# Expert products of a routed feed-forward layer: the sixth tile in two groups of the array, token quarters in pairs, four banks throughout

## The chip, the cores and the metric

The kernel runs on one core of a Trainium2 chip. The number that counts is the device time of one execution in microseconds. The core has a matrix engine (TensorE, "PE" in the profile, with its weight loads as "PEld"), VectorE ("DVE"), ScalarE ("ACT"), GpSimd ("POOL") and SyncE ("SP"), which run side by side and wait for each other by semaphores. Matrix products are written to a memory of 128 partitions by eight banks of 512 float32 columns each (`ps` in the program).

## The reference

One layer on 4096 tokens of width 256, in float32. The first half is a linear attention with a residual and a norm. The second half, which the change touches, sends 512 tokens to each of eight experts:

```python
def _L0_ffn_ref(x, Wr, br, W_up, b_up, W_down, b_down):
    E = 8; GS = 2; F = int(256 * 4 * (2.0 / 3.0))     # F = 682
    logits = xf @ Wr + br
    Sm = softmax(logits)
    G_t, idx_t = jax.lax.top_k(Sm.T, n_tok // E)      # 512 tokens for each expert
    tokens = xf[idx]
    mid = silu(einsum('keh,ehf->kef', tokens, W_up[group]) + b_up[group])
    out = einsum('kef,efh->keh', mid, W_down) + b_down
    y = zeros.at[idx].add(G[..., None] * out)
```

The result goes through a residual and a norm once more.

## The kernel before

The program is written by hand for each engine, one queue of instructions each, with semaphores between them. Attention, the first norm and the routing logits come first; then a search of the 512th largest probability for experts 0 to 3 (the "first half"), and then the eight experts in order. The same search for experts 4 to 7 runs in small steps inside experts 0 and 1, and the selection from it in expert 2.

An expert `e` on TensorE (`expert(e)`, L777 on) is, in this order:

1. The first product ("up"). F = 682 hidden columns are FT = 6 tiles, five of 128 and a sixth of FR = 42. A tile is two float32 matmuls (c = 0, 1) of 512 tokens, written into bank `f % 2` (L785). In the trace each float32 matmul is two records with a weight load each, so a tile is four records. ScalarE takes each tile out with bias and Silu into `mid` (L1360) and raises `s_mid`.
2. The token lists of expert e+2 (L757, 32 small bf16 matmuls), then `turn(e + 1)`: eight transposes of the gathered tokens of the next expert into banks 2 and 3 (L772), which ScalarE copies out.
3. The second product ("down", L816). The 512 tokens are KT = 4 quarters j of 128. A quarter is six matmuls of 256 columns, the sixth over 43 rows: 42 hidden rows and a row of ones that brings in the bias. That is twelve records. At the end of a quarter `s_dmm` rises, and VectorE multiplies it by the gate into `yb` (L1190) and raises `s_y`. Experts below LATE = 6 use banks 4 and 5 in turn, the last two use 4, 5, 2, 3 (`down_bank`).

In experts 0 and 1 the search of the second half runs between these. VectorE's `guess(r)` makes seven candidates and seven counts (L1120, L1124); TensorE's `count_second(r)` sums them over partitions in one small bf16 matmul (L744) that waits for `s_cnt2`; VectorE's `settle(r)` takes the result (L1131, L1134). Two rounds fall in the up stage (after tiles 3 and 5) and two in the down stage (after quarters 1 and 3). VectorE's order in the down stage is: `yb` of quarter 0, guess, `yb` of quarter 1, settle, and the same again for quarters 2 and 3.

After `yb` of an expert GpSimd adds the rows into `ysum` by an indirect DMA (L1465). After expert 5's adds `ysum` is read back (L566, L1490), and the last norm is made on VectorE, GpSimd and ScalarE (L1376) while TensorE computes experts 6 and 7. SyncE loads `wup_s` (one for two experts) and `wdn_s` (one for each expert, L526 and L528) and stores the output.

Of the kernel before, what the change touches and what calls it, by code (L numbers as in the profile page):

```python
# [27 lines left out]
P = 128  # L28
ALU = mybir.AluOpType
ACT = mybir.ActivationFunctionType  # L30
# [6 lines left out]
D = 256  # L37
C = D // P
# [4 lines left out]
BLK = TB * P  # L43
NT = N // P
NB = NT // TB
E = 8
GS = 2
G = E // GS
F = int(D * 4 * (2.0 / 3.0))
FT = -(-F // P)  # L50
FR = F - (FT - 1) * P
KSEL = N // E
KT = KSEL // P
EPS = 1e-5
# [7 lines left out]
LATE = E - GS  # L62
# [36 lines left out]
def constants():  # L99
# [18 lines left out]
    sign = [1.0] * (CAND + 1) + [-1.0]  # L118
    steps = sign + [KSEL - 0.5] * (CAND - 1) + [2.0 * KSEL - N - 1.0]
    for base, bits in ((0, BITS - 16), (1, 16)):  # L120
# [10 lines left out]
def build(nc, x, xt, xtq, wqkv, bq, bv, wp, wpn, cols, rows, wr, wup, bup, wdn, cst, steps, out):  # L131
    with ExitStack() as ctx:
        def sb(name, shape, dt=F32):
            return ctx.enter_context(nc.sbuf_tensor(name, shape, dt))

        def sem(name):
            return ctx.enter_context(nc.semaphore(name))
# [4 lines left out]
        ps = ctx.enter_context(nc.psum_tensor("ps", [P, 8, 512], F32))  # L142
# [20 lines left out]
        bup_s = sb("bup_s", [P, G, FT])  # L163
# [81 lines left out]
        dead = ht_all[:].rearrange("p c n -> p (c n)")  # L245
        mid = dead[:, 0:FT * KSEL].rearrange("p (f k) -> p f k", f=FT)
        hot = dead[:, FT * KSEL:FT * KSEL + NT * P // 2].bitcast(BF16).rearrange("p (k s) -> p k s", s=NT)
        iotas = sb("iotas", [P, P, NT], BF16)
# [5 lines left out]
        gate = sb("gate", [P, E, KT])  # L254
        wup_s = sb("wup_s", [P, C, F])
        wdn_s = sb("wdn_s", [P, FT, D])
        xg = sb("xg", [P, 2, KT, ROW])
        xgt = sb("xgt", [P, C, KSEL])
        yb = sb("yb", [P, KT, D])
# [97 lines left out]
        s_wdn = sem("s_wdn")  # L357
# [9 lines left out]
        s_xt = sem("s_xt")  # L367
        s_umm = sem("s_umm")
        s_mid = sem("s_mid")
        s_midone = sem("s_midone")  # L370
        s_dmm = sem("s_dmm")
        s_y = sem("s_y")
# [56 lines left out]

        def down_bank(e, j):  # L430

            return (4, 5, 2, 3)[j] if e >= LATE else 4 + j % 2

        def stand(eng, semaphore, value):

# [43 lines left out]
        def _(sp):  # L479
# [44 lines left out]
            def load_down(e):  # L524
                full = (FT - 1) * P
                sp.dma_start(wdn_s[:, 0:FT - 1, :],  # L526
                             wdn[e, 0:full, :].rearrange("(f p) d -> p f d", p=P)).then_inc(s_wdn, 16)
                sp.dma_start(wdn_s[0:FR + 1, FT - 1, :], wdn[e, full:F + 1, :]).then_inc(s_wdn, 16)  # L528

            load_up(0)  # L530
            load_down(0)
# [54 lines left out]
        def _(pe):  # L586
# [55 lines left out]
            for c in range(C):  # L642
                mm = pe.transpose(ps[0:1, 5, c * P:(c + 1) * P], kh[:, c, D:D + 1], ident)
# [4 lines left out]
            for c in range(C):  # L648
                half = slice(c * P, (c + 1) * P)
                for h in range(C):  # L650
                    pe.matmul(ps[:, 6, half], kht[:, h, half], wqkv_s[:, h, W_V + c * P:W_V + (c + 1) * P],
                              start=(h == 0), stop=False)
                mm = pe.matmul(ps[:, 6, half], k1row[:, half], bv_s[:, half], start=False, stop=True)
# [6 lines left out]
            for c in range(C):  # L660
                for h in range(C):
                    mm = pe.matmul(ps[:, 7, (4 + c) * E:(5 + c) * E], wpn_s[:, h, c * P:(c + 1) * P], cw[:, h, 0, :],
                                   start=(h == 0), stop=(h == C - 1))
# [77 lines left out]
            def count_second(r):  # L741

                pe.wait_ge(s_cnt2, r + 1)
                pe.matmul(ps[:, 7, 0:CAND2], same[:], cnt2[:], start=True, stop=True).then_inc(s_tot2, 1)  # L744
# [16 lines left out]
            def turn(e):  # L761

                if e:

                    pe.wait_ge(s_gat[e % 2], 16 * KT * (e // 2 + e % 2))
                for k in range(KT):
                    if e == 0:
                        if k == KT // 2:
                            warm(1, BLK // 2)
                        pe.wait_ge(s_first[k], 16)  # L770
                    for c in range(C):
                        mm = pe.transpose(ps[:, 2 + c, k * P:(k + 1) * P], xg[:, e % 2, k, c * P:(c + 1) * P], ident)  # L772
                mm.then_inc(s_xtmm, 1)

            def expert(e):
                last = e == E - 1
                pe.wait_ge(s_xt, C * e + C)  # L777
                if e % GS == 0:
                    pe.wait_ge(s_wup, 16 * (e // GS) + 16)
                for f in range(FT):  # L780
                    width = P if f < FT - 1 else FR

                    pe.wait_ge(s_mid, e * FT + (f + 1))
                    for c in range(C):
                        mm = pe.matmul(ps[0:width, f % 2, :], wup_s[:, c, f * P:f * P + width], xgt[:, c, :],  # L785
                                       start=(c == 0), stop=(c == C - 1))
                    mm.then_inc(s_umm, 1)
                    if e == 0 and f == 1:
                        count_second(1)
                    if e < 2 and f in (3, FT - 1):  # L790
                        count_second(2 + 4 * e + f // 4)
                    if e == 2 and f == 1:
                        totals_of(1)
                    if e == 2 and f == 3:
                        places_of(1)
                if e + 2 < E and e != 2:
                    lists(e + 2)
                if not last:
                    turn(e + 1)
                pe.wait_ge(s_wdn, 32 * e + 32)  # L800
                for j in range(KT):
                    bank = down_bank(e, j)
                    if last:

                        pe.wait_ge(s_y, LATE * KT + (j + 3))
                    elif e < LATE or j < 2:

                        pe.wait_ge(s_y, e * KT + (j + 1))
                    else:

                        pe.wait_ge(s_xt, C * E)
                    for f in range(FT):
                        rows_ = P if f < FT - 1 else FR + 1
                        if j == 0:
                            pe.wait_ge(s_mid, e * FT + (f + 3))
                        mm = pe.matmul(ps[:, bank, 0:D], mid[0:rows_, f, j * P:(j + 1) * P], wdn_s[0:rows_, f, :],  # L816
                                       start=(f == 0), stop=(f == FT - 1))
                    mm.then_inc(s_dmm, 1)
                    if e < 2 and j % 2:
                        count_second(4 + 4 * e + j // 2)  # L820
                    if e == 2 and j == 0:
                        lists(4)

            def warm(count, width):
# [17 lines left out]
        def _(dve):  # L842
# [45 lines left out]
            for part in range(1, PARTS):  # L888
                at = slice(32 * part, 32 * part + 32)
# [117 lines left out]
            dve.wait_ge(s_soft, 1)  # L1007
            dve.tensor_tensor(shifted[:], lg[:], mx[:].unsqueeze(2).to_broadcast(wide), ALU.subtract).then_inc(s_soft, 1)

            dve.memset(mid[0:64, FT - 1, :], 1.0).then_inc(s_midone, 1)  # L1010
            dve.wait_ge(s_exp, 1)
            dve.tensor_reduce(sm[:], lg[:], AX.X, ALU.add).then_inc(s_soft, 1)
            dve.wait_ge(s_soft, 3)
# [38 lines left out]
            for r in range(HIGH):  # L1052
                at = cand[:] if r else start_of(0)
# [16 lines left out]
            for r in range(HIGH, ROUNDS):  # L1070
                at = cand[:] if r > HIGH else start_of(HIGH + 1)
# [3 lines left out]
            def choose(h, values, level_):  # L1075
# [11 lines left out]
                dve.wait_ge(s_pick, done + 4)  # L1087
                dve.tensor_scalar(ends[:, 3:4], ends[:, 0:1], -1.0, float(KSEL), ALU.mult, ALU.add).then_inc(s_pick, 1)
                dve.wait_ge(s_pick, done + 5)
# [79 lines left out]
            def expert(e):  # L1169
                if e == 2:  # L1170
                    dve.wait_ge(s_thr2, ROUNDS2 + 1)
                    choose(1, sv2[:], thr2[:, 0:1])
                    gates(e + 1)
                    spread(e + 2)
                else:
                    if e:
                        spread(e + 2)
                    if e < 2:
                        for r in range(2 + 4 * e, 4 + 4 * e):
                            guess(r)  # L1180
                            settle(r)
                    numbers(e + 2)
                    gates(e + 1)

                dve.wait_ge(s_ybfree, e + 2)
                for j in range(KT):
                    if e < 2 and j % 2:
                        guess(4 + 4 * e + j // 2)
                    dve.wait_ge(s_dmm, KT * e + (j + 1))
                    dve.tensor_scalar(yb[:, j, :], ps[:, 4 + j % 2, 0:D], gate[:, e, j:j + 1], None, ALU.mult).then_inc(s_y, 1)  # L1190
                    if e == 2 and j == 0:
                        numbers(e + 2)
                    if e < 2 and j % 2:
                        settle(4 + 4 * e + j // 2)
# [81 lines left out]
        def _(act):  # L1276
# [58 lines left out]
            for r in range(ROUNDS):  # L1335
                if r in (0, HIGH):
                    now = S_ROUND + 2 * LANES * (0 if r == 0 else HIGH + 1) + LANES
                    at = stp[:, now:now + LANES]
                else:
                    at = cand[:]  # L1340
# [14 lines left out]
                    act.copy(xgt[:, c, :], ps[:, 2 + c, :]).then_inc(s_xt, 1)  # L1355

            def up(e, f):
                width = P if f < FT - 1 else FR
                act.wait_ge(s_umm, FT * e + (f + 1))
                act.activation(mid[0:width, f, :], ps[0:width, f % 2, :], ACT.Silu,  # L1360
                               bias=bup_s[0:width, e // GS, f:f + 1]).then_inc(s_mid, 1)

            def expert(e):
                for f in range(FT):
# [203 lines left out]
```

## Time and profile before

| | |
|---|---|
| median of 3 runs | 437.6 us (437.48 to 438.69) |
| the profiled execution | 435.77 us, of which the span in the trace is 434.0 us |
| TensorE busy | 366.4 us, 84% of the span |
| VectorE, ScalarE, GpSimd busy | 235.1, 147.7, 165.4 us |
| mean granted TensorE clock | 0.925 of full |
| the down products (L816) | 384 records, 95.4 us busy |
| the up products (L785) | 192 records, 88.0 us busy |

A busy share is an average over stages. The chain of waits tells which engine sets the time in which stage. The times of the rows are microseconds from the start of the span; the profiled execution is 1.8 us below the median of the three runs.

### The profile page before, as it was taken

To read this page: it belongs to the slowest core of one execution; us is meant where nothing else is said; L and a number is where in the kernel's file an instruction comes from. 1 tells how busy PE (TensorE), PEld (TensorE's weight loads), DVE (VectorE), ACT (ScalarE), POOL (GpSimd) and SP (SyncE) were. 2 spreads that over 40 slices of the span, in tenths; PEclk is the share of its full clock that TensorE was granted. 3 is DMA by queue.
4 is the path that set the end of the run, shared out by engine and by line. 5 is a ranking of instruction groups with operands and counts; after the bars stand their busy time and mean duration, and the time that the engine had idled before them with its cause. 6 is when DMAs were issued, how large, how long until landed. Compare 5 with 4: busy or idle time off the path is not lost.

```text
span 434.0 us, 5612 instructions
## 1 busy us (share of the span) xinstructions
PE 366.4 (84%) x1639; PEld 241.8 (56%) x1639; DVE 235.1 (54%) x885; ACT 147.7 (34%) x350; POOL 165.4 (38%) x250
## 2 busy tenths in 40 slices
PE   5999999899997980114899999999999999999930
PEld 4788886567775650003438566474756657464620
DVE  2555553787888888878663736513130311059450
ACT  1433332444685885330031120403112030347600
POOL 0310043001567884001703542436344243564853
PEclk9999999999999995555699999999999999999985
DMA  8945544500132554900301452515433272689641
GB/s 270 302 137 171 168 145 147 178 0 2 49 123 100 194 170 148 11 0 2 87 12 52 88 116 63 76 51 109 120 84 48 53 138 69 113 280 373 219 163 48
DMA packets 49630, 50.75 MB, mean 117 GB/s; under 512 B 12137, under 2 KB 42562, under 8 KB 49602
## 3 DMA queue, kind: packets, MB, share of 16 engines
q1 hardware_dynamic: 43650, 40.32, 31.6%
q0 software_dynamic: 5952, 10.10, 11.6%
q8 instruction: 13, 0.21, 0.2%
q14 instruction: 15, 0.12, 0.1%
HBM read 32.97 MB, written 17.43 MB: 116 GB/s over the span
## 4 chain that ended last, share of the span: by engine, by line
PE 62%; DVE 12%; POOL 11%; issue 6%; DMA 4%; ACT 1%; POOLq 0%; SPq 0%; DVEq 0%; ACTq 0%
PE ps L816 16%; PE ps L785 15%; PE ps L615 7%; PE ps L623 6%; PE ps L599 6%; PE ps L757 3%; PE ps L693 3%; POOL rstd L1412 3%; DVE qexp L1031 2%; PE ps L706 2%; PE ps L772 1%; DMA out<-h_all 1%; DMA heads<-ysum,idx 1%; POOL ysum L1465 1%; POOL xg L1458 1%
## 5 line engine op out<-in xcount | busy, mean ns | idle before, releaser
L816 PE MATMUL ps<-wdn_s,ht_all 128*128 128x256 f32 (+1 forms) x384 | 95.4, 394 | 0.0
L785 PE MATMUL ps<-xgt,wup_s 128*128 128x512 f32 (+1 forms) x192 | 88.0, 610 | 0.1
L816 PEld LDWEIGHTS ps<-wdn_s,ht_all 128*128 128x128 f32 (+1 forms) x384 | 67.7, 189 | 25.0 <-issue 18.4
L1360 ACT ACTIVATE ht_all<-ps,bup_s 128x512 f32<-128x512 f32 (+1 forms) x48 | 33.0, 687 | 122.6 <-PE ps L785 122.6
L1458 POOL DMA_INDIRECT xg<-table,idx x32 | 32.4, 1013 | 89.8 <-DVE idx L1158 46.4
L785 PEld LDWEIGHTS ps<-xgt,wup_s 128*128 128x128 f32 (+1 forms) x192 | 33.3, 182 | 48.0 <-issue 48.0
L1465 POOL DMA_INDIRECT ysum<-yb,idx x24 | 40.6, 1693 | 46.5 <-DVE yb L1190 41.0
L1190 DVE TENSOR_SCALAR yb<-ps,gate 128x256 f32<-128x256 f32 x24 | 11.6, 484 | 55.7 <-PE ps L816 55.7
L599 PE MATMUL ps<-wqkv_s,heads 128*128 128x264 f32 x128 | 33.8, 413 | 5.9 <-DMA heads<-xt 5.2
L706 PE MATMUL ps<-wp_s,turned 128*128 128x264 f32 x128 | 33.7, 385 | 0.0
L599 PEld LDWEIGHTS ps<-wqkv_s,heads 128*128 128x128 f32 x128 | 26.1, 205 | 11.0 <-issue 6.2
L615 PE MATMUL ps<-h_all,heads 128*128 128x258 f32 (+1 forms) x128 | 30.5, 382 | 0.0
L623 PE MATMUL ps<-ht_all,wqkv_s 128*128 128x512 f32 x64 | 30.2, 593 | 0.0
L615 PEld LDWEIGHTS ps<-h_all,heads 128*128 128x128 f32 x128 | 24.1, 190 | 4.4 <-DVE heads L864 0.8
L1412 POOL TENSOR_TENSOR rstd<-ve,cs 128x2 f32<-128x2 f32 (+1 forms) x34 | 26.0, 765 | 0.2
L693 PEld LDWEIGHTS ps<-kvk,qt 128*128 128x128 f32 x128 | 18.4, 190 | 11.4 <-issue 6.2
L1284 ACT ACTIVATE heads<-heads 128x512 f32<-128x512 f32 x16 | 10.1, 629 | 40.0 <-DVE heads L856 40.0
L706 PEld LDWEIGHTS ps<-wp_s,turned 128*128 128x128 f32 x128 | 21.8, 189 | 2.3
L693 PE MATMUL ps<-kvk,qt 128*128 128x136 f32 x128 | 19.7, 284 | 3.3 <-DVE qt L906 2.1
L1407 POOL TENSOR_TENSOR ve<-mv,cs 128x2 f32<-128x2 f32 (+1 forms) x34 | 8.0, 235 | 37.3 <-ACT z L1308 34.3
L1315 ACT ACTIVATE x<-us,shift,rstd 128x256 f32<-128x256 f32 x32 | 19.5, 611 | 4.5 <-POOL shift L1417 4.5
L757 PEld LDWEIGHTS ps<-pay,ht_all 128*128 128x128 bf16 x256 | 16.5, 167 | 7.8 <-DVE ht_all L1150 4.8
(191 smaller groups left out, 526.4 us busy)
## 6 DMA issues: line engine op xcount, KB each, us to landing
wdn_s<-wdn SPq DMA_DIRECT2D x8, 640.0 KB
heads<-xt SPq DMA_DIRECT2D x8, 512.0 KB, 3.8
h_all<-x SPq DMA_DIRECT2D x8, 512.0 KB, 5.1
ht_all<-xtq SPq DMA_DIRECT2D x8, 512.0 KB, 3.6
table<-x SPq DMA_DIRECT2D x32, 128.0 KB, 1.7
ysum<-x SPq DMA_DIRECT2D x32, 128.0 KB, 1.8
h_all<-ysum SPq DMA_DIRECT2D x8, 512.0 KB, 8.7
out<-h_all SPq DMA_DIRECT2D x8, 512.0 KB, 5.2
```

The costliest lines, as they stand in the source:

```text
L599: mm = pe.matmul(ps[:, bank + u, 0:D + E], ht_ring[:, j // 2, c, at:at + P], wqkv_s[:, c, D:W_V], start=(c == 0), stop=(c == C - 1))
L615: mm = pe.matmul(ps[:, 2 + c, 0:HC], key[:, back % 4, u, c * P:(c + 1) * P], h_all[:, bass.ds(i * 8 + (2 * back + u), 1), :].rearrange("p ...
L623: mm = pe.matmul(ps[:, m, :], wqkv_s[:, c, m * P:(m + 1) * P], ht_all[:, c, bass.ds(n * BLK, BLK)], start=(c == 0), stop=(c == C - 1))
L693: mm = pe.matmul(ps[:, 2 + t % 2, c * (P + HH):(c + 1) * (P + HH)], qt[:, c, t * P:(t + 1) * P], kvk[:, c, :], start=True, stop=True)
L706: mm = pe.matmul(bank, turned[:, (t - 1) % TB, c, :], wp_s[:, c, :], start=False, stop=(c == C - 1))
L757: mm = pe.matmul(ps[:, 6, 0:2 * KT], hot[:, :, s], pay[:, s].rearrange("p w k -> p (w k)"), start=(s == 0), stop=(s == NT - 1))
L785: mm = pe.matmul(ps[0:width, f % 2, :], wup_s[:, c, f * P:f * P + width], xgt[:, c, :], start=(c == 0), stop=(c == C - 1))
L816: mm = pe.matmul(ps[:, bank, 0:D], mid[0:rows_, f, j * P:(j + 1) * P], wdn_s[0:rows_, f, :], start=(f == 0), stop=(f == FT - 1))
L1360: act.activation(mid[0:width, f, :], ps[0:width, f % 2, :], ACT.Silu, bias=bup_s[0:width, e // GS, f:f + 1]).then_inc(s_mid, 1)
L1412: pool.tensor_tensor(rstd[:, tile, first:last], ve[:, t, first:last], cs[:, C_HALF:C_HALF + last - first], ALU.pow).then_inc(s_rs, 1)
L1458: pool.indirect_dma_start(out=xg[:, e % 2, j, :], out_offset=None, in_=table[:, :], in_offset=bass.IndirectOffsetOnAxis(ap=idx[:, e, j:j + ...
L1465: pool.indirect_dma_start(out=ysum[:, :], out_offset=bass.IndirectOffsetOnAxis(ap=idx[:, e, j:j + 1], axis=0), in_=yb[:, j, :], in_offset= ...
```

## The change

The sixth tile no longer takes the array alone. In the up product its 42 columns are computed twice side by side, in the lower and the upper half of the array's columns (`tile_position=(0, 0)` and `(0, 64)`), each for half of the tokens: quarters 0 and 2 land in partitions 0 to 41, quarters 1 and 3 in partitions 64 to 105, in columns 0 to 255 of the bank. ScalarE takes them out with two activations instead of one. In the down product two quarters form a pair: first the five full tiles of both, then the sixth tile of one from rows 0 to 42 and of the other from rows 64 to 106 (`tile_position=(0, 0)` and `(64, 0)`), each in its own bank. For that the last 43 rows of `wdn_s` are loaded twice, the biases of the sixth tile stand twice, and the ones are set in all 128 partitions of columns 0 to 255. All experts use banks 4, 5, 2, 3; `turn(e + 1)` therefore waits for the `yb` of the expert before, and the second pair waits until ScalarE has copied the turned tokens out. The small matmul of the search follows a pair, as it followed a second quarter, and in expert 2 the lists of expert 4 follow the first pair instead of quarter 0.

```diff
         def down_bank(e, j):
-            return (4, 5, 2, 3)[j] if e >= LATE else 4 + j % 2
+            return (4, 5, 2, 3)[j]
...
-                sp.dma_start(wdn_s[0:FR + 1, FT - 1, :], wdn[e, full:F + 1, :]).then_inc(s_wdn, 16)
+                for side in range(2):
+                    sp.dma_start(wdn_s[side * SIDE:side * SIDE + FR + 1, FT - 1, :], wdn[e, full:F + 1, :]).then_inc(s_wdn, 16)
...
+                        if f < FT - 1:
+                            mm = pe.matmul(ps[:, f % 2, :], wup_s[:, c, f * P:(f + 1) * P], xgt[:, c, :],
+                                           start=(c == 0), stop=(c == C - 1))
+                        else:
+                            for side in range(2):
+                                at = side * SIDE
+                                mm = pe.matmul(ps[at:at + FR, f % 2, 0:HALVES].rearrange("p (a k) -> p a k", a=2),
+                                               wup_s[:, c, f * P:F],
+                                               xgt[:, c, :].rearrange("p (a b k) -> p b a k", a=2, b=2)[:, side],
+                                               start=(c == 0), stop=(c == C - 1), tile_position=(0, at))
...
+                pe.wait_ge(s_wdn, 48 * e + 48)
+                for pair in range(KT // 2):
+                    for j in (2 * pair, 2 * pair + 1):
+                        if e:
+                            pe.wait_ge(s_y, (e - 1) * KT + (j + 3))
+                        if pair and not last:
+                            pe.wait_ge(s_xt, C * (e + 2))
+                        for f in range(FT - 1):
+                            if j == 0:
+                                pe.wait_ge(s_mid, e * FT + (f + 3))
+                            pe.matmul(ps[:, down_bank(e, j), 0:D], mid[:, f, j * P:(j + 1) * P], wdn_s[:, f, :],
+                                      start=(f == 0), stop=False)
+                    if pair == 0:
+                        pe.wait_ge(s_mid, e * FT + (FT + 2))
+                    for side in range(2):
+                        at = slice(side * SIDE, side * SIDE + FR + 1)
+                        pe.matmul(ps[:, down_bank(e, 2 * pair + side), 0:D], mid[at, FT - 1, pair * P:(pair + 1) * P], wdn_s[at, FT - 1, :],
+                                  start=False, stop=True, tile_position=(side * SIDE, 0)).then_inc(s_dmm, 1)
+                    if e < 2:
+                        count_second(4 + 4 * e + pair)
...
-            dve.memset(mid[0:64, FT - 1, :], 1.0).then_inc(s_midone, 1)
+            dve.memset(mid[:, FT - 1, 0:HALVES], 1.0).then_inc(s_midone, 1)
...
+                    for side in range(2):
+                        at = slice(side * SIDE, side * SIDE + FR)
+                        last = act.activation(mid[at, f, 0:HALVES], ps[at, f % 2, 0:HALVES], ACT.Silu, bias=bup_s[at, e // GS, f:f + 1])
+                    last.then_inc(s_mid, 1)
```

How TensorE's queue reads in the down stage of expert 1, first before the change (`same` and `cnt` are the operands of the search's small matmul, `ht_all` holds `mid`):

```order
L816 MATMUL ps<-wdn_s,ht_all 128x256 [waits s_mid,s_y,s_wdn]
L816 MATMUL ps<-wdn_s,ht_all 128x256 [waits s_mid] x5
L816 MATMUL ps<-wdn_s,ht_all 128x256 [waits s_y]
L816 MATMUL ps<-wdn_s,ht_all 128x256 x5
L744 MATMUL ps<-cnt,same 128x7 [waits s_cnt2]
```

And the same stretch of TensorE's queue now:

```order
L825 MATMUL ps<-wdn_s,ht_all 128x256 [waits s_mid,s_y,s_wdn]
L825 MATMUL ps<-wdn_s,ht_all 128x256 [waits s_mid] x4
L825 MATMUL ps<-wdn_s,ht_all 128x256 [waits s_y]
L825 MATMUL ps<-wdn_s,ht_all 128x256 x4
L831 MATMUL ps<-wdn_s,ht_all 128x256 [waits s_mid]
L831 MATMUL ps<-wdn_s,ht_all 128x256
L747 MATMUL ps<-cnt,same 128x7 [waits s_cnt2]
```

Quarter 0 was complete after its own six matmuls; it is now complete after the first of the two L831, behind the ten full ones of both quarters. L747 still stands right behind the second of them.

VectorE's queue in the down stage of expert 0, before the change (L1190 is `yb`, L1120 and L1124 are the guess, L1131 and L1134 settle it):

```order
L1190 TENSOR_SCALAR yb<-ps,gate 128x256 [waits s_dmm,s_ybfree]
L1120 TENSOR_TENSOR cand<-thr,stp 128x7 [waits s_thr2]
L1124 TENSOR_SCALAR junk,cnt<-sv,cand 128x128 [waits s_cand2]
L1124 TENSOR_SCALAR junk,cnt<-sv,cand 128x128 x6
L1190 TENSOR_SCALAR yb<-ps,gate 128x256 [waits s_dmm]
L1131 SCALAR_TENSOR_TENSOR thr<-ps,cand 128x7 [waits s_tot2]
```

And now:

```order
L1204 TENSOR_SCALAR yb<-ps,gate 128x256 [waits s_dmm,s_ybfree]
L1134 TENSOR_TENSOR cand<-thr,stp 128x7 [waits s_thr2]
L1138 TENSOR_SCALAR junk,cnt<-sv,cand 128x128 [waits s_cand2]
L1138 TENSOR_SCALAR junk,cnt<-sv,cand 128x128 x6
L1204 TENSOR_SCALAR yb<-ps,gate 128x256 [waits s_dmm]
L1145 SCALAR_TENSOR_TENSOR thr<-ps,cand 128x7 [waits s_tot2]
```

Nothing moved here but the line numbers: the guess still stands behind the `yb` of the pair's first quarter.

## Rows read from the trace of the kernel before

**Rows 1.** The page: TensorE's busy share and granted clock in 40 slices.

```profile
PE   5999999899997980114899999999999999999930
...
PEclk9999999999999995555699999999999999999985
```

**Rows 2.** The chain that ended last (start, length, what), expert 3 and after expert 5.

```profile
293.75 10.62 PE ps L785 x24
304.37 2.08 PE ps L757 x32
306.45 0.93 PE ps L772 x8
307.38 11.73 PE ps L816 x48
...
369.85 0.50 DVE yb L1190
...
370.61 1.62 POOL ysum L1465
```

**Rows 3.** Timeline of weight loads, expert 1's down stage (start, length, count, idle before).

```profile
264.48 0.29 PEld L816 LDWEIGHTS ps<-wdn_s,ht_all 43*128 43x128 f32 x2 [0.33 <-issue]
265.10 2.02 PEld L816 LDWEIGHTS ps<-wdn_s,ht_all 128*128 128x128 f32 x10 [0.33 <-issue]
267.46 0.29 PEld L816 LDWEIGHTS ps<-wdn_s,ht_all 43*128 43x128 f32 x2 [0.33 <-issue]
```

**Rows 4.** Timeline of weight loads, sixth tile of expert 3's up stage.

```profile
302.45 0.15 PEld L785 LDWEIGHTS ps<-xgt,wup_s 128*42 128x42 f32 x2 [0.76 <-issue]
302.92 0.12 PEld L785 LDWEIGHTS ps<-xgt,wup_s 128*42 128x42 f32 x1 [0.31 <-issue]
```

**Rows 5.** Timeline of ScalarE in expert 7's up stage: two tiles taken out.

```profile
395.14 0.69 ACT L1360 ACTIVATE ht_all<-ps,bup_s 128x512 f32<-128x512 f32 x1 [1.46 <-PE ps L785]
...
396.86 0.69 ACT L1360 ACTIVATE ht_all<-ps,bup_s 128x512 f32<-128x512 f32 x1 [0.54 <-PE ps L785]
```

**Rows 6.** Timeline of TensorE, expert 0's down stage.

```profile
230.75 5.93 PE L816 MATMUL ps<-wdn_s,ht_all 128*128 128x256 f32 x24
236.61 0.18 PE L744 MATMUL ps<-cnt,same 128*128 128x7 bf16 x1
236.65 6.01 PE L816 MATMUL ps<-wdn_s,ht_all 128*128 128x256 f32 x24
242.60 0.18 PE L744 MATMUL ps<-cnt,same 128*128 128x7 bf16 x1
```

**Rows 7.** Timeline of VectorE beside Rows 6: quarter 0, end of the guess, quarter 1.

```profile
233.81 0.48 DVE L1190 TENSOR_SCALAR yb<-ps,gate 128x256 f32<-128x256 f32 x1 [3.35 <-PE ps L816]
...
236.27 0.09 DVE L1124 DVE_READ_ACCUMULATOR junk<-sv,cand 128x1 bf16 x1
236.72 0.48 DVE L1190 TENSOR_SCALAR yb<-ps,gate 128x256 f32<-128x256 f32 x1 [0.36 <-PE ps L816]
```

**Rows 8.** Timeline of VectorE, the settle after expert 1's sixth up tile.

```profile
253.57 0.17 DVE L1131 SCALAR_TENSOR_TENSOR thr<-ps,cand 128x7 f32<-128x7 f32 x1 [1.20 <-PE ps L744]
```

**Rows 9.** Timeline of ScalarE in the tail: expert 7's sixth tile between rows of the norm.

```profile
404.70 0.67 ACT L1360 ACTIVATE ht_all<-ps,bup_s 42x512 f32<-42x512 f32 x1
405.27 3.54 ACT L1376 ACTIVATE h_all<-h_all,heads 128x256 f32<-128x256 f32 x7
```

**Rows 10.** Timeline of SyncE: the second load of wdn_s for expert 2.

```profile
268.60 0.39 SPq L528 DMA_DIRECT2D wdn_s<-wdn  x1
```

**Rows 11.** Table by stretch: PE, PEld, DVE, ACT, POOL busy, granted clock, DMA share.

```profile
80.50:82.50 2.00, 0.00 (x0) 0.00 (x0) 1.93 (x10) 0.00 (x0) 0.00 (x0) 1.00 0.95 330
...
162.50:164.40 1.90, 0.00 (x0) 0.00 (x0) 1.71 (x6) 1.18 (x5) 1.76 (x6) 0.99 0.41 139
164.50:170.00 5.50, 0.00 (x0) 0.00 (x0) 4.69 (x14) 2.10 (x4) 3.56 (x12) 0.50 0.56 187
212.30:219.00 6.70, 5.70 (x11) 2.83 (x11) 4.90 (x22) 1.17 (x3) 3.12 (x4) 0.50 0.33 91
```

More of the change, by code:

```diff
@@ L51 @@
 FR = F - (FT - 1) * P
+SIDE = P // 2
+HALVES = BLK // 2
 KSEL = N // E
@@ L780, in expert @@
                 for f in range(FT):
-                    width = P if f < FT - 1 else FR
                     pe.wait_ge(s_mid, e * FT + (f + 1))
                     for c in range(C):
-                        mm = pe.matmul(ps[0:width, f % 2, :], wup_s[:, c, f * P:f * P + width], xgt[:, c, :],
-                                       start=(c == 0), stop=(c == C - 1))
+                        if f < FT - 1:
[8 more added lines that the diff above has]
+                                               start=(c == 0), stop=(c == C - 1), tile_position=(0, at))
                     mm.then_inc(s_umm, 1)
@@ L798, in expert @@
                 if not last:
+                    if e:
+                        pe.wait_ge(s_y, e * KT + 2)
                     turn(e + 1)
[L800 to L821, printed above, removed]
+                pe.wait_ge(s_wdn, 48 * e + 48)
@@ new lines, in expert @@
+                for pair in range(KT // 2):
+                    for j in (2 * pair, 2 * pair + 1):
+                        if e:
+                            pe.wait_ge(s_y, (e - 1) * KT + (j + 3))
[14 more added lines that the diff above has]
+                        count_second(4 + 4 * e + pair)
+                    if e == 2 and pair == 0:
@@ L1189, in expert @@
                     dve.wait_ge(s_dmm, KT * e + (j + 1))
-                    dve.tensor_scalar(yb[:, j, :], ps[:, 4 + j % 2, 0:D], gate[:, e, j:j + 1], None, ALU.mult).then_inc(s_y, 1)
-                    if e == 2 and j == 0:
+                    dve.tensor_scalar(yb[:, j, :], ps[:, down_bank(e, j), 0:D], gate[:, e, j:j + 1], None, ALU.mult).then_inc(s_y, 1)
+                    if e == 2 and j == 1:
                         numbers(e + 2)
@@ L1357, in up @@
             def up(e, f):
-                width = P if f < FT - 1 else FR
                 act.wait_ge(s_umm, FT * e + (f + 1))
-                act.activation(mid[0:width, f, :], ps[0:width, f % 2, :], ACT.Silu,
-                               bias=bup_s[0:width, e // GS, f:f + 1]).then_inc(s_mid, 1)
+                if f < FT - 1:
+                    act.activation(mid[:, f, :], ps[:, f % 2, :], ACT.Silu, bias=bup_s[:, e // GS, f:f + 1]).then_inc(s_mid, 1)
+                else:
+                    for side in range(2):
+                        at = slice(side * SIDE, side * SIDE + FR)
+                        last = act.activation(mid[at, f, 0:HALVES], ps[at, f % 2, 0:HALVES], ACT.Silu, bias=bup_s[at, e // GS, f:f + 1])
+                    last.then_inc(s_mid, 1)
             def expert(e):
@@ L1534 @@
     bup[:, :F] = L0_ffn_b_up
+    bup[:, (FT - 1) * P + SIDE:(FT - 1) * P + SIDE + FR] = L0_ffn_b_up[:, (FT - 1) * P:]
     cst, steps = constants()
```

## The prediction

> **What bounds the kernel now.** I read the page's slices first: TensorE is nine tenths busy or more, at the full 2.4 GHz level, from about 220 us almost to the end [rows 1]. The chain of waits then says which of that work sets the time. Through the experts it is TensorE alone: expert 3 is 10.62 + 2.08 + 0.93 + 11.73 = 25.36 us with no wait between them, and experts 2, 4 and 5 have no other engine in it either [rows 2]. At 369.8 the chain leaves TensorE: the last `yb` of expert 5, GpSimd's adds into `ysum`, the read back, the norms and the stores. Experts 6 and 7 compute beside that. So a microsecond that TensorE saves in experts 0 to 5 counts in full, and what it saves in 6 and 7 counts for nothing. The other half of the reading is VectorE's search in experts 0 and 1, which lies beside TensorE with little room.
>
> **Switching into and out of the sixth tile.** Ten loads of full weights run for 2.02 us; taking off the last load (0.19) and the short first step (0.29 - 0.19 = 0.10) leaves eight steps of 0.216 us. That is the pace of a 256 wide record. Two sixth tiles of the down stage start 2.98 us apart, and in between lie twelve records, 12 x 0.216 = 2.59 [rows 3]. The 0.39 left over are two switches, one into the 43 row form and one out of it, 0.195 us each; the load behind each is not drawn ahead (0.33 idle before it). Before, an expert switches eight times in its down stage; with pairs four times. That saves 0.78 us per expert, 3.1 us for experts 2 to 5. Experts 0 and 1 are counted below. The up stage goes in and out once, before and after.
>
> The Trainium skill, in TensorEngine Tiling (Array Packing), Key Properties, says that changing the tiling mode, and not just the tile, drains the engine. The trace agrees that something like it is paid, 0.195 us each; no row shows the step from one tile to the other within a mode. By that rule the step costs nothing and the sum stands as it is; without the rule it could be that of rival 5.
>
> **Overlap of the two groups.** No row shows two groups of the array at work at once, so the gain is bounded. In program order the pair's four records are A1 A2 (first quarter) and B1 B2 (second). Lower bound: no overlap, 4 x 0.216 = 0.86 us, gain 0. Upper bound: A beside B throughout, two steps, gain 0.43. I take the way the rows show loads to go: a load starts when the record before it starts, and its record can run 0.10 us later (the step between the two loads of a switch) [rows 3]. Then B1 starts 0.10 after A2 instead of 0.216, gain 0.11 per pair, 0.22 per expert, 0.9 us for experts 2 to 5. For the up stage a tile now takes 396.86 - 395.14 = 1.72 us for four records of 512 [rows 5]. After the change it is eight records of 256, A1 A2 B1 B2 twice, 1.73 us without overlap. A 42 column load is ready after 0.15 - 0.12 = 0.03 us [rows 4], so at the three places where the group changes a record starts 0.03 instead of 0.216 after the one before: 3 x 0.186 = 0.56, and the tile takes 1.17. Gain 0.55 per expert, 3.3 us over six. The bounds here are 0 and 0.86 per expert, 0 and 5.2 in all.
>
> **The search in experts 0 and 1.** This is the term against the change. Before, `yb` of quarter 0 starts at 233.81, the guess ends at 236.27 + 0.09 = 236.36, and TensorE reaches the small matmul that waits for it at 236.61: the guess is hidden by quarter 1 with 0.25 us to spare [rows 6, 7]. After the change quarter 0 is complete only behind the ten full matmuls of both quarters, and VectorE's queue has the guess behind its `yb`. TensorE's queue has the small matmul right behind the pair, and behind it the second pair or the next expert. From the start of a pair to the first `yb` it is 233.81 - 230.75 = 3.06 now, and ten more records of 0.216 make 5.22. From there to the end of the guess it is 236.36 - 233.81 = 2.55, and an allowance of 0.05 for the signal. TensorE so reaches the small matmul at 5.22 + 2.55 + 0.05 = 7.82 and goes on at about 7.9, having stood idle some 2.6 us. Two quarters with their small matmul take 5.94 now (5.90 and, to 242.60 + 0.03, 5.98) [rows 6]. Each pair of experts 0 and 1 is 1.98 us longer: four of them, +7.9 us. What these pairs save in switches and overlap is inside the 7.9, since VectorE now sets their end. The guesses in the up stage are not in the way: VectorE had been idle 1.20 us before the settle behind the sixth tile [rows 8], more than the 0.55 that the tile shrinks.
>
> **The tail.** Expert 7's sixth activation stands in ScalarE's queue ahead of the rows of the norm, on the chain: it takes 405.27 - 404.70 = 0.57 us of the queue. Two of 256 columns take what the rows beside them take, 3.54 us for seven with the last at its full length, about 0.49 each: 0.98, +0.4 us [rows 9]. At the end of expert 5 the two last quarters are complete close together, so the last `yb` queues behind the other: +0.1. In the other experts the second activation has the transposes and the ten full matmuls ahead of its reader.
>
> **Edits taken at nothing.** The third DMA of `wdn_s` costs 0.39 us of SyncE's queue [rows 10] and 43 KB; nothing on TensorE waits for `wdn_s`, which has the next up stage, lists and turn (some 13 us) to arrive. The two loads ahead of the output stores push the next store by 0.4 us, but later stores wait for ScalarE anyway; uncovered it would be 0.4. The wait of `turn(e + 1)` asks for a `yb` that was made 10 us earlier. The second pair waits for ScalarE's copies, which take about 1.1 us and have over 4 us of full matmuls before them. Expert 2's lists come later by under 3 us and are needed by expert 3's turn, over 15 us on.
>
> **The sum.** -3.1 (switches) - 0.9 (down overlap) - 3.3 (up overlap) + 7.9 (guess) + 0.4 + 0.1 (tail) = +1.1 us. On the profiled execution, 435.77, that is 436.9; that execution is 1.8 us below the median of the three runs, so against the median I forecast 437.6 + 1.1 = **438.7 us**.
>
> **Rivals.**
> 1. *Loads run further ahead.* If a load of the free group is made before A2 starts, B1 starts with A2: each change of group gains a full 0.216. Down 0.43 per expert (1.7 in all), up 0.64 (3.8), the last `yb` +0.2, sum -3.1 - 1.7 - 3.8 + 7.9 + 0.4 + 0.2 = -0.1: 437.5 us. For it: nothing in the rows forbids it. Against it: each load shown starts with the record before. The Trainium skill, TensorE: Matmul & The Clock Gate, Part 3 (The mechanism), says it: a load for another row group is pulled ahead of matmuls in flight, and starts lie about 4 ns apart. No row here shows it. 0.15.
> 2. *No overlap.* Float32 records of two groups run one after another. -3.1 + 7.9 + 0.4 and about 0.1 for the up tile: +5.3, 442.9 us. For it: in every row shown one record follows another, even where forms change. 0.25.
> 3. *The clock falls in a stall.* TensorE stood still from 80.5 to 82.5 and kept 1.00; after it stopped at 162.5 the clock was at 0.50, its 1.2 GHz level, from 164.5 on [rows 11]. The four stalls of 2.6 us are a little longer than the one and much shorter than the other. The one short stretch at that level, 212.3 to 219.0, is 6.7 us [rows 11]; work of that length at half speed costs half of it, 3.4 us, and a stretch half as long 1.7: 440.4 to 442.1 us with one fall, more with several. It decides from a stall in which the level falls at all. 0.18.
> 4. *Four records in two steps*, the upper bounds: -3.1 - 3.4 - 5.2 + 7.9 + 0.4 = -3.4, 434.2 us. It needs A1 and B1 side by side although A2 stands between them. 0.07.
> 5. *Each step from group to group pays a switch* of 0.195 us, without overlap: three in each up stage and two in each down stage, 6 x 0.59 + 4 x 0.39 = 5.1 on top of rival 2: 448.0 us. 0.07.
>
> **How the numbers follow.** The forecast has 0.28, the rivals 0.15, 0.25, 0.18, 0.07 and 0.07. A measurement of this kernel can tell about 0.3%, 1.3 us, from no change: 436.3 to 438.9. The forecast lies near that upper edge, so I give 0.17 of its chance to "same" and 0.11 to "slower"; rival 1 is "same" but for 0.02. Faster 0.09 (rival 4 and that 0.02), same 0.30, slower 0.61. The range leaves out rival 4 below and rival 5 with the several falls above: 437.0 to 444.5.
>
> **What would show it.** The waits by engine should show TensorE's small matmul of the search (L747) waiting for VectorE's guess four times by about 2.6 us in experts 0 and 1; if it doesn't, the largest term is wrong. The chain should read about 23.8 us for expert 3 instead of 25.36 (23.5 with rival 1, 24.6 with rival 2). The four records of a pair should take about 0.75 us and the sixth up tile about 1.2. The table by stretch should show 1.00 through 219 to 380; anything lower is rival 3. The prediction is wrong above all if overlap is much better or absent.

## The result, and the profile after

| | before | after |
|---|---|---|
| median | 437.6 us | 442.0 us (440.04 to 443.27, 7 runs) |
| ratio to before | | 1.0091, 95% interval 1.0065 to 1.0116 |
| profiled execution, its span | 435.77, 434.0 us | 440.04, 438.2 us |
| mean granted TensorE clock | 0.925 | 0.915 |

The change makes the kernel 0.9% slower, 4.0 us by the ratio and 4.4 by the medians. The profiled execution, from which the rows come, is the fastest of the seven. All runs from which ratios are taken were fast ones; of those below one was slow (439.19 us, groups without pairs). The forecast was 438.7 us in a range of 437.0 to 444.5, with slower as the likeliest side at 0.61. The page's two TensorE rows of the changed kernel, in 40 slices of the span, stand against [rows 1]:

```profile
PE   4789999899997991114897797799999999998730
...
PEclk9999999999999997555699899899999999999885
```

Busy is no longer nine tenths in four of the slices 22 to 26 (experts 0 and 1), and the clock has dents in slices where it had none. The table of TensorE's waits (who for whom, us in total, times, longest) tells where the lost busy time lies:

```profile
PE ps L747 <- DVE junk L1138: 10.7, 4, 2.7
...
PE ps L825 <- DMA wdn_s<-wdn: 3.6, 1, 3.6
```

L747 is the small matmul of the search, L1138 VectorE's guess. There are four waits of 2.64 to 2.71 us, where there was none. In TensorE's timeline of expert 0's down stage, against [rows 6], they are the idle time ahead of L747 (the wait for `wdn_s` lies in expert 7, beside the chain):

```profile
231.55 4.48 PE L825 MATMUL ps<-wdn_s,ht_all 128*128 128x256 f32 x20
235.96 0.70 PE L831 MATMUL ps<-wdn_s,ht_all 43*128 43x256 f32 x4
239.37 0.18 PE L747 MATMUL ps<-cnt,same 128*128 128x7 bf16 x1 [2.71 <-DVE junk L1138]
239.41 6.25 PE L825 MATMUL ps<-wdn_s,ht_all 128*128 128x256 f32 x20
245.59 0.70 PE L831 MATMUL ps<-wdn_s,ht_all 43*128 43x256 f32 x4
248.93 0.18 PE L747 MATMUL ps<-cnt,same 128*128 128x7 bf16 x1 [2.64 <-DVE junk L1138]
```

Twenty full records take 4.48 us the first time and 6.25 the second. The table by stretch says why (busy time of PE, PEld, DVE, ACT, POOL, then the granted clock, the DMA share and GB/s):

```profile
236.70:239.30 2.60, 0.00 (x0) 0.00 (x0) 2.50 (x17) 0.00 (x0) 0.00 (x0) 1.00 0.22 58
239.40:240.40 1.00, 1.00 (x6) 0.90 (x7) 0.54 (x3) 0.00 (x0) 0.00 (x0) 1.00 0.00 0
240.40:243.80 3.40, 3.40 (x10) 2.65 (x9) 0.00 (x0) 0.00 (x0) 0.00 (x0) 0.50 0.00 0
...
278.00:281.40 3.40, 3.40 (x5) 1.35 (x4) 1.34 (x7) 0.41 (x1) 3.02 (x2) 0.51 0.57 126
...
359.90:363.20 3.30, 3.30 (x13) 2.94 (x13) 0.41 (x3) 1.07 (x2) 1.73 (x2) 0.50 0.57 196
```

TensorE stood still to 239.4, worked 1.0 us at 2.4 GHz, then 3.4 us at 1.2 GHz. A second such stretch follows the fourth standstill, and a third comes at 359.9 with no standstill before it. In 3.4 us at half speed 1.7 us of work is lost. Expert 3 has none of this. Its chain, against [rows 2]:

```profile
302.34 8.78 PE ps L788 x20
311.12 1.00 PE ps L793 x8
312.12 2.08 PE ps L760 x32
314.20 0.93 PE ps L775 x8
315.13 4.32 PE ps L825 x20
319.45 0.63 PE ps L831 x4
320.08 4.51 PE ps L825 x20
324.60 0.63 PE ps L831 x4
```

It takes 325.23 - 302.34 = 22.89 us instead of 25.36. The sixth up tile is 1.00 us, the four records of a pair 0.63. Their weight loads show how (timeline of PEld in expert 2, against [rows 3], which has two loads in 0.29 us):

```profile
294.60 0.30 PEld L831 LDWEIGHTS ps<-wdn_s,ht_all 43*128 43x128 f32 x4 [0.33 <-issue]
```

Four loads in 0.30 us are two and two at the same time. The single records of this pair agree: the first two start 7 ns apart at 294.60, the other two 7 ns apart at 294.92, and only these other two raise `s_dmm`. So the first records of both quarters run together, and then the second records. The groups do work side by side, from the first record on.

**Where the 4.2 us of the span went**, by the chains of both kernels:

| stretch | before | after | difference |
|---|---|---|---|
| start to expert 0's up stage | 215.11 | 217.43 | +2.32 |
| expert 0 up to its down stage | 15.80 | 14.28 | -1.52 |
| pairs of expert 0 | 11.87 | 17.40 | +5.53 |
| expert 1 up to its down stage | 13.62 | 12.77 | -0.85 |
| pairs of expert 1 | 11.87 | 15.76 | +3.89 |
| expert 2 | 25.48 | 24.70 | -0.78 |
| experts 3 and 4 | 50.68 | 45.73 | -4.95 |
| expert 5 | 25.39 | 24.62 | -0.77 |
| expert 5's last `yb` to the end | 64.15 | 65.47 | +1.32 |

The first row is in code that the change doesn't touch. Among the kernels below this start lies anywhere from 214.5 to 218.8 us, at 215.11 in one that has the same code up to there as the changed kernel (the one that fills the standstill). Of the second row, 0.8 is the sixth tile and 0.7 comes from the start: the clock rises to 1.00 near 219 to 220 in both, so a later start has less of its work at half speed.

### The profile page after: what moved, and what is told of

Same layout as the page of the kernel before. It is cut to its first block, busy times and chain, and to the rows that moved or that the text cites. A ratio compares the mean times of both kernels' runs of the same rounds, so it can differ in the third digit from the quotient of the medians.

```text
span 438.2 us, 5710 instructions
## 1 busy us (share of the span) xinstructions
PE 352.5 (80%) x1671; PEld 242.6 (55%) x1671; DVE 237.3 (54%) x885; ACT 149.7 (34%) x358; POOL 164.4 (38%) x250
## 4 chain that ended last, share of the span: by engine, by line
PE 59%; DVE 16%; POOL 11%; issue 7%; DMA 4%; ACT 2%; POOLq 0%; SPq 0%; DVEq 0%; ACTq 0%
PE ps L788 13%; PE ps L825 13%; PE ps L618 6%; PE ps L626 6%; PE ps L602 5%; PE ps L760 3%; PE ps L696 3%; POOL rstd L1430 3%; DVE qexp L1045 2%; PE ps L709 2%; DVE junk L1138 2%; PE ps L831 2%; PE ps L775 2%; DMA out<-h_all 1%; PE ps L793 1%
## 5 line engine op out<-in xcount | busy, mean ns | idle before, releaser
L825 PE MATMUL ps<-wdn_s,ht_all 128*128 128x256 f32 x320 | 76.7, 398 | 3.6 <-DMA wdn_s<-wdn 3.6
L788 PE MATMUL ps<-xgt,wup_s 128*128 128x512 f32 x160 | 74.5, 620 | 0.8 <-ACT ht_all L1374 0.6
L825 PEld LDWEIGHTS ps<-wdn_s,ht_all 128*128 128x128 f32 x320 | 62.7, 200 | 14.3 <-DMA wdn_s<-wdn 4.1
L1374 ACT ACTIVATE ht_all<-ps,bup_s 128x512 f32<-128x512 f32 x40 | 27.4, 686 | 116.8 <-PE ps L788 116.8
L788 PEld LDWEIGHTS ps<-xgt,wup_s 128*128 128x128 f32 x160 | 30.4, 197 | 38.6 <-issue 36.6
L602 PE MATMUL ps<-wqkv_s,heads 128*128 128x264 f32 x128 | 32.6, 401 | 7.9 <-DMA heads<-xt 5.3
L602 PEld LDWEIGHTS ps<-wqkv_s,heads 128*128 128x128 f32 x128 | 25.2, 199 | 12.6 <-issue 8.2
```

Source lines behind the costliest of these rows:

```text
L602: mm = pe.matmul(ps[:, bank + u, 0:D + E], ht_ring[:, j // 2, c, at:at + P], wqkv_s[:, c, D:W_V], start=(c == 0), stop=(c == C - 1))
L788: mm = pe.matmul(ps[:, f % 2, :], wup_s[:, c, f * P:(f + 1) * P], xgt[:, c, :], start=(c == 0), stop=(c == C - 1))
L825: pe.matmul(ps[:, down_bank(e, j), 0:D], mid[:, f, j * P:(j + 1) * P], wdn_s[:, f, :], start=(f == 0), stop=False)
L1374: act.activation(mid[:, f, :], ps[:, f % 2, :], ACT.Silu, bias=bup_s[:, e // GS, f:f + 1]).then_inc(s_mid, 1)
```

## The experiments

The theory after this reading: (a) the guess behind the `yb` of the first quarter holds TensorE four times, some 2 us longer for each pair; (b) the two groups run fully side by side, which with half the switches wins 2.5 us per expert; (c) the standstills bring half clock stretches. The rivals: pairs and four banks make TensorE wait whatever VectorE's order is; the gain comes from pairing and not from the groups; the stretches at half clock come from the thinner sixth tile.

**The guess ahead of the first quarter's multiplication.** On the changed kernel:

```diff
-                    if e < 2 and j % 2:
+                    if e < 2 and j % 2 == 0:
                         guess(4 + 4 * e + j // 2)
                     dve.wait_ge(s_dmm, KT * e + (j + 1))
```

> The changed kernel, with VectorE's guess moved ahead of the multiplication of a pair's first quarter in experts 0 and 1; nothing else differs. Theory (the guess behind the first quarter is what holds TensorE): the four waits of 2.64 to 2.71 us of TensorE's small matmul disappear, a pair with its small matmul takes about 5.25 us instead of 7.9, and the half clock stretches behind two of these stalls go with them. From the kernel before: 6 experts x 2.47 us = -14.8, tail +1.4, one half clock stretch in the lists about +1.7: 426 us, between 424 and 428. Rival (pairs and four banks make TensorE wait whoever is first in VectorE's queue): the wait moves to another row, less than half of the 10.6 us of the stalls is won, 436 us or more.

Measured: 422.6 us (421.48 to 425.4), ratio to before 0.9655 (0.9605 to 0.9704). That is below the 424 to 428 expected. TensorE's timeline of expert 0's down stage in this kernel has no idle time:

```profile
230.91 4.48 PE L825 MATMUL ps<-wdn_s,ht_all 128*128 128x256 f32 x20
235.32 0.70 PE L831 MATMUL ps<-wdn_s,ht_all 43*128 43x256 f32 x4
235.96 0.18 PE L747 MATMUL ps<-cnt,same 128*128 128x7 bf16 x1
236.00 4.56 PE L825 MATMUL ps<-wdn_s,ht_all 128*128 128x256 f32 x20
```

VectorE's guess now starts at 230.73, beside the ten full matmuls, and both `yb` follow at 236.06. A pair takes 5.1 us instead of 7.9, and from 220 to 374 us the clock reads 1.00 throughout (the row of that one stretch, same columns as above):

```profile
220.00:374.00 154.00, 154.00 (x776) 100.05 (x776) 55.32 (x237) 38.16 (x63) 68.80 (x54) 1.00 0.43 98
```

So (a) holds and its rival falls: with the guess early, pairs and banks make TensorE wait for nothing in the down stages. The place of one call in VectorE's queue decides between 0.9% slower and 3.5% faster. The half clock stretch that I had allowed for in the lists (1.7 us) did not come in the profiled execution, which is half of the miss. The other half lies between executions and I can't assign it: the spans of the two profiled executions differ by 434.0 - 421.1 = 12.9 us, the medians by 15.1.

**One group only.** The kernel above with the up product as it was before, and in the down stage both sixth tiles from rows 0 to 42, still in pairs:

```diff
-                        at = slice(side * SIDE, side * SIDE + FR + 1)
-                        pe.matmul(ps[:, down_bank(e, 2 * pair + side), 0:D], mid[at, FT - 1, pair * P:(pair + 1) * P], wdn_s[at, FT - 1, :],
-                                  start=False, stop=True, tile_position=(side * SIDE, 0)).then_inc(s_dmm, 1)
+                        j = 2 * pair + side
+                        pe.matmul(ps[:, down_bank(e, j), 0:D], mid[0:FR + 1, FT - 1, j * P:(j + 1) * P], wdn_s[0:FR + 1, FT - 1, :],
+                                  start=False, stop=True).then_inc(s_dmm, 1)
```

> As the kernel with the guess moved ahead, but the sixth tile uses one group of the array: up as in the kernel before (42 columns, 512 tokens), down in pairs from rows 0 to 42 for both quarters, loaded once. It keeps pairs, banks and the halved number of switches and takes the overlap away. Theory (four records in two steps, a switch 0.195 us): expert 3 takes 25.36 - 4 x 0.195 = 24.6 us, the four down records of a pair 0.86 instead of 0.43 us beyond two switches, the sixth up tile 1.7 us; 437.6 - 6 x 0.78 = 432.9 us, about 7 us or more above the kernel with both groups. Rival (the pairing gave most of the gain, the groups little): expert 3 near 22.9 us and a time within 2 us of that kernel.

Measured: 434.4 us (432.39 to 435.9), ratio 0.9902 (0.987 to 0.9934), 11.8 us above the kernel with both groups. The chain of its expert 3:

```profile
296.54 8.78 PE ps L787 x20
305.32 1.84 PE ps L790 x4
307.16 2.00 PE ps L759 x32
...
310.09 4.32 PE ps L820 x20
314.41 1.06 PE ps L826 x4
315.47 4.51 PE ps L820 x20
319.98 1.06 PE ps L826 x4
```

Expert 3 takes 321.04 - 296.54 = 24.50 us, 0.86 less than before. Of that, 0.78 lies in the down stage, 321.04 - 310.09 = 10.95 us instead of 11.73 [rows 2]: this is what pairing alone wins, 0.195 us for each of the four switches saved. The other 0.08 is the lists, 2.00 us here and 2.08 before and in the changed kernel, with the same code in all three. The groups win 1.84 - 1.00 = 0.84 in the up tile and 1.06 - 0.63 = 0.43 in each pair, 1.70 per expert; with the 0.78 that is 2.48, and the chains of before and after differ by 2.47. This is (b), and its rival (near 22.9 us without the groups) falls. The 0.43 is two of four records, the 0.84 half of the tile. This kernel also had a half clock stretch at 290.3, behind the lists of expert 2 and with the plain sixth tile:

```profile
290.30:293.70 3.40, 3.40 (x10) 2.69 (x9) 0.00 (x0) 0.00 (x0) 2.50 (x3) 0.50 0.19 48
```

The stretch at 359.9 of the changed kernel, also around lists and transposes, therefore needs neither a standstill nor the groups. The kernel with one group has one more, from 75.4 to 78.6 in the attention, where its code is that of the changed kernel, with TensorE at work all the time before it. What brings these on stays open.

**Filling the standstill.** On the changed kernel:

```diff
                     if e < 2:
+                        for _ in range(2):
+                            pe.matmul(ps[:, 0, :], ident, cs[:, 0:BLK], start=True, stop=True)
                         count_second(4 + 4 * e + pair)
```

> The changed kernel with two products of 512 columns of constants added ahead of the search's small matmul behind each pair of experts 0 and 1 (results unused): at full clock 1.7 of the 2.6 us in which TensorE stands still are filled, and the end of a pair is still set by VectorE. Theory (the two half clock stretches of 3.4 us at 240 and 278 come from the standstill): both are gone, the stall stays, and the time is 3.4 us below the changed kernel where it has both, 438.5 us. Rival (the stretches come from something else, such as the thinner sixth tile): they stay, 442 us.

Measured: 437.0 us (434.04 to 439.76), ratio 0.9989 (0.9963 to 1.0014), where the theory had 438.5. TensorE's timeline and two stretches of the table:

```profile
234.06 0.70 PE L831 MATMUL ps<-wdn_s,ht_all 43*128 43x256 f32 x4
234.69 1.98 PE L835 MATMUL ps<-cs 128*128 128x512 f32 x4
237.47 0.18 PE L747 MATMUL ps<-cnt,same 128*128 128x7 bf16 x1 [0.79 <-DVE junk L1140]
```

```profile
237.70:242.00 4.30, 4.30 (x20) 3.50 (x19) 0.34 (x3) 0.00 (x0) 0.00 (x0) 1.00 0.00 0
...
281.50:364.00 82.50, 82.50 (x441) 55.51 (x440) 20.58 (x47) 19.57 (x33) 36.63 (x29) 1.00 0.42 92
```

The first pair still takes 7.84 us (229.81 to 237.65 on its chain), since VectorE sets it, but no half clock follows any of the four in the profiled execution. Work that nobody uses makes the changed kernel 1.0% faster, 4.5 to 5 us, somewhat more than the 3.4 expected from the two stretches of the one profile. So (c) holds for the stretches behind standstills; its rival, the thin tile, is in this kernel too and falls as their cause.

**The late guess on the kernel before.** No groups, no pairs, no new banks, only:

```diff
-                    if e < 2 and j % 2:
-                        guess(4 + 4 * e + j // 2)
                     dve.wait_ge(s_dmm, KT * e + (j + 1))
+                    if e < 2 and j % 2:
+                        guess(4 + 4 * e + j // 2)
```

> The kernel before, with one change: in experts 0 and 1 VectorE starts the guess only after the second quarter of a pair is complete, ahead of that quarter's multiplication. No groups, pairs or new banks. Theory (the stalls of the changed kernel are the guess's late start and not the tiling): TensorE's small matmul (L744) waits four times, about 2.2 us each (2.55 less the 0.40 of the multiplication, plus the signal), +8.8 us, and some of the stalls bring a half clock stretch of 3.4 us (1.7 us each): 446 to 450 us. Rival (the stall belongs to the pairs and four banks): no wait, 438 us.

Measured: 455.3 us (453.24 to 456.56), ratio 1.0419 (1.0356 to 1.0481). The waits, and the stretches behind the four standstills:

```profile
PE ps L744 <- DVE junk L1124: 9.0, 4, 2.3
```

```profile
240.50:243.90 3.40, 3.23 (x9) 2.61 (x10) 0.74 (x5) 0.00 (x0) 0.00 (x0) 0.50 0.00 0
250.70:254.10 3.40, 3.40 (x5) 1.36 (x5) 3.33 (x8) 0.00 (x0) 2.64 (x2) 0.50 0.65 176
274.60:278.00 3.40, 3.40 (x9) 2.36 (x8) 0.08 (x1) 0.00 (x0) 0.00 (x0) 0.50 0.00 0
284.80:288.20 3.40, 3.40 (x6) 1.36 (x5) 1.18 (x6) 0.69 (x1) 3.09 (x2) 0.50 0.59 130
```

The waits came as expected, 9.0 us for 8.8. The total was 5 us over my upper end. All four standstills of 2.25 us were followed by a half clock stretch, 6.8 us in all, where the upper end had room for about 3.6; that explains 3 of the 5 us, and for the rest nothing is shown. The stall and its clock penalty need nothing of the tiling.

**Groups without pairs.** The changed kernel with each quarter's sixth tile behind its own five, VectorE's order untouched:

```diff
-                    if pair == 0:
-                        pe.wait_ge(s_mid, e * FT + (FT + 2))
-                    for side in range(2):
+                        if j == 0:
+                            pe.wait_ge(s_mid, e * FT + (FT + 2))
+                        side = j % 2
```

> The changed kernel with the quarters of the down stage not paired: each quarter's sixth tile follows its own five full tiles, in its own row group; up in two column groups, banks and loads as changed; VectorE's queue untouched. Theory: the guess is hidden again (no waits for it), the down stage keeps its eight switches and has no overlap (11.7 us), the up stage keeps its gain of 0.83 us per expert: 437.6 - 6 x 0.83 + 1.4 in the tail = 434.0 us, between 432.5 and 436. Rival (groups cost something elsewhere, such as more half clock stretches): above 437.

Measured: 435.0 us (432.0 to 439.19), ratio 0.9932 (0.9898 to 0.9967), where 434.0 was expected. TensorE waits for no guess. On its chain expert 3 is 24.40 us and its down stage 317.21 - 305.48 = 11.73 us, as before the change, with 1.00 for the sixth up tile and 0.63 for the two records of each single quarter:

```profile
301.59 1.00 PE ps L793 x8
302.59 1.96 PE ps L760 x32
304.55 0.93 PE ps L775 x8
305.48 2.16 PE ps L825 x10
307.64 0.63 PE ps L831 x2
```

Two records take the 0.63 us that four take in a pair, which is the overlap once more. It shows too that the pairing, not the groups, made the guess late.

**Four banks alone.** The kernel before with this and the waits that belong to it:

```diff
-            return (4, 5, 2, 3)[j] if e >= LATE else 4 + j % 2
+            return (4, 5, 2, 3)[j]
```

> The kernel before with four banks for all experts and the waits that belong to them, and nothing else. Both theories: TensorE never waited for a bank in the rows of before, so 437.6 us within 1 us; if four banks by themselves cost or win more than that, the accounts of the changed kernel are off by it.

Measured: 438.1 us (435.23 to 439.77), ratio 1.0001 (0.9976 to 1.0025). Nothing, as expected.

**The last expert in the plain form**, on the kernel with the early guess (one activation, one load of the last rows):

```diff
-                for side in range(2):
+                for side in range(1 if e == E - 1 else 2):
                     sp.dma_start(wdn_s[side * SIDE:side * SIDE + FR + 1, FT - 1, :], wdn[e, full:F + 1, :]).then_inc(s_wdn, 16)
```

> The kernel with the guess moved ahead, with expert 7 alone put back to the plain form (42 columns for 512 tokens, rows 0 to 42 for all quarters, one load of the last 43 rows, one activation). Theory (of the tail's 1.35 us some 0.4 is ScalarE's second activation and the rest the extra load in SyncE's queue ahead of the output stores): TensorE's wait for wdn_s in expert 7 shrinks, the stretch from expert 5's last multiplication to the end goes from 65.4 back to about 64.3 us, 421.4 us. Rival (the tail's extra time is spread of the transfers): the stretch stays at 65.4, 422.6 us.

Measured: 423.8 us (423.19 to 424.55), ratio 0.9693 (0.9635 to 0.9751); the kernel with the early guess had 0.9655 (0.9605 to 0.9704). TensorE's wait for `wdn_s` in expert 7 fell from 3.6 to 0.2 us and the activation was back at 0.57, yet from expert 5's last `yb` to the end it is still 65.5 us. The chain now runs through another transfer:

```profile
397.46 0.95 POOL heads L1518
398.41 0.30 issue
398.71 4.71 DMA heads<-ysum,idx
```

In the changed kernel it ran through ScalarE and the output stores, where [rows 9] had one activation of 0.57:

```profile
408.12 0.36 ACT ht_all L1378
408.48 0.01 issue
408.49 0.47 ACT ht_all L1378
...
413.54 6.15 DMA out<-h_all
```

So my theory of this tail falls. The two activations and the extra load are on the chain or beside it, but the last rows that are read back reach VectorE as late: it starts on them 403.44 - 356.04 = 47.4 us after that `yb`, 47.3 in the changed kernel and 46.5 before the change. Of the 1.3 us, 0.4 is the second `yb` (0.87 us for two behind each other, where one took 0.50), which all kernels with pairs keep, and 0.2 to 0.3 the landing of the adds. For the rest no single cause was found; with everything plain but paired (the one group kernel) the tail is 64.45 us. This stays open.

## Why the prediction was right, and where its terms were not

The sign, the range and the largest term, the stalls of the search, held. The middle was 3.3 us low, and that it was so near is luck: the overlap was taken 4.3 us too small and the clock's 5.1 us were left out of the sum, and these two misses have opposite signs. Point by point, on the spans:

1. **What bounds the kernel.** Right. What TensorE saved in experts 3 and 4 came out in full, and its stalls too.
2. **The search: +7.9 us.** Right. The three pairs without half clock in them take 7.84, 7.84 and 7.92 us instead of 5.94; four such are +7.8. The waits are 2.64 to 2.71 us where the text had 2.6, and two experiments tie them to VectorE's order.
3. **Switches: 0.195 us each.** Right: 0.78 us per expert in the down stage measured with pairs alone, 0.78 forecast. The drain on changing the mode that the Trainium skill states (TensorEngine Tiling (Array Packing), Key Properties) agrees with it: halving the number of mode changes saved 0.195 us for each, and the step from one group to the other shows no cost.
4. **Overlap: mis-sized.** The forecast took a load to start with the record before it, and counted 0.22 us down and 0.55 up per expert. Measured are 0.86 and 0.84, the upper bounds and rival 4, to which I gave 0.07. The failed step is the order A1 A2 B1 B2: I carried a rule from loads of one group over to two, and took the second quarter's first record to stand behind the first quarter's second. The loads run two and two at once. The Trainium skill, TensorE: Matmul & The Clock Gate, Part 3 (The mechanism), has starts a few ns apart in different groups; the records agree, with starts 7 ns apart and four records in the time of two. The prediction named this under rival 1, but starts together are rival 4. Worth 1.70 - 0.77 = 0.93 us per expert in experts 2 to 5 and 0.84 - 0.55 = 0.29 in the up stages of 0 and 1, 4.3 us in all.
5. **The clock: priced in a rival and left out of the sum.** Rival 3, at 0.18, was right in kind: two stretches of 3.4 us behind standstills of 2.71 and 2.64 us, 1.7 us each, the lower of its two prices. A third, in the lists and transposes of expert 5, no case had. Together +5.1 us in the profiled execution. The chance should have been above one half: the rows of before had one pause of 2.05 us that kept the clock, and I read that as a reason for 2.6 us to be safe.
6. **The tail: +0.5 us forecast, +1.3 measured.** ScalarE's two activations take 0.87 us on the chain for 0.57, +0.3 where +0.4 was worked out. The last `yb` costs 0.4, not 0.1. The extra load of `wdn_s` was taken at nothing, with the next up stage, lists and turn to arrive in. Expert 7 makes no lists and no turn, and there TensorE waited 3.6 us for it, off the chain; with one load less the wait was 0.2.
7. **Unchanged code: +1.6 us.** The later start less what the clock gave back, not a matter of the change.

The forecast's terms for experts 2 to 5 summed to -6.2; measured without half clock it is -9.9. So: -9.9, -1.7 (up stages of 0 and 1), +7.8, +5.1, +1.3, +1.6 = +4.2 us, the difference of the spans. The combination of both rivals, groups at the upper bound and the clock, is what happened; each was written down alone, and none of the cases had both.

## What to carry to other kernels

When several results are made complete together that used to come one by one, look at every engine that takes work from them: what it had in its queue between them loses its cover, even though its own code is unchanged. Move that work ahead of the first result's consumer; here this turned 0.9% slower into 3.5% faster. And price a stall of TensorE at its length plus a half clock stretch behind it, not at its length alone: six of the eight unfilled standstills of 2.25 to 2.71 us in experts 0 and 1 had one, at 1.7 us of lost work each.

## What the runs showed of the hardware

Two row groups (43 rows each, separate banks) of float32 products run fully side by side: four records of 256 columns in the 0.63 us of two. So do two column groups (42 columns each, one bank): eight records of 256 columns in 1.00 us, where one group took 1.84 us for four records of 512. Going into or out of the 43 row form cost 0.195 us each.

Standstills of TensorE of 2.25 us were followed four times of four by 3.4 us at the 1.2 GHz level, those of 2.64 to 2.71 us two times of four, and those of 0.8 us with filler work before them never in the profiled execution. The pause of 2.05 us in the kernel before was not, and neither was one of 2.60 us early in the changed kernel (10.57 to 13.17). In or right behind the waits of 3.2 to 3.6 us for `wdn_s` in expert 7 of four kernels the level fell each time, for 3.4 us twice and for 6.8 us twice. So the length of a standstill alone doesn't say whether the clock falls, and a stretch can be longer than 3.4 us.

The same level also came where no standstill was: among the short bf16 products of the lists and the transposes behind them, once each in two kernels, and once in the attention of the kernel with one group.
